# Decoder norm: last bias accumulated by TensorE, silu read from the PSUM bank, slots of stages and transfers laid anew

## The diff under test

`dec_shift` is gone from VectorE. TensorE adds `ln_b` to the scaled values in the bank with one product: the left side is the first column of the identity, broadcast to 128 columns, so that each output row gets row 0 of `ln_b_all`. ScalarE takes silu from the bank or accumulator and writes `g`; it is now the one that waits for the store of the block before and that frees the bank. Nearly all slots of SyncE, GpSimd, ScalarE, TensorE and VectorE have other values, of which the diff below keeps the decoder's.

```diff
-POOL_DEC_SCALE = (30.6875, 33.4375)
+POOL_DEC_SCALE = (31.8125, 33.75)
-ACT_DEC_SILU = (39.6875, 34.75)
-ACT_DEC_SQUARE = (28.625, 31.125)
+ACT_DEC_SILU = (31.75, 34.8125)
+ACT_DEC_SQUARE = (29.875, 30.625)
-ACT_DEC_SEED = (25.75, 27.625)
+ACT_DEC_SEED = (25.4375, 27.875)
-PE_Y = (17.8125, 21, 23.625, 29.625, 30.8125, 33.0625, 40.3125, 41.5)
+PE_Y = (16.0625, 20.6875, 26.0625, 32.3125, 35.5, 37.9375, 42.5, 43.0625)
-PE_DECODE = (36.25, 40.0625)
+PE_DECODE = (38.9375, 40.25)
+PE_DEC_BIAS = (40.9375, 44.1875)
-DVE_DEC_SCALE = (31.9375, 33.8125)
-DVE_DEC_SHIFT = (32.875, 34.875)
+DVE_DEC_SCALE = (31.0625, 33.5625)
...
             def dec_silu(blk, q):
-                wait_dec_drained(act, blk, q)
-                act.activation(g[:, q, :], g[:, q, :], ACT.Silu).then_inc(g_silu, 1)
+                if not is_first(blk):
+                    act.wait_ge(out_stored, 1 + 16 * QUAD * blk)
+                act.wait_ge(d_biased, 2 * blk + q + 1)
+                ins = act.activation(g[:, q, :], dec_out[q][:, :], ACT.Silu)
+                if q == 0:
+                    drained(ins, "DEC")
+                else:
+                    ins.then_inc(acc_drained, 1)
...
+            def dec_bias(blk, q):
+
+                pe.wait_ge(d_scaled, 2 * blk + q + 1)
+                pe.matmul(dec_out[q][:, :], ident[:, 0:1].to_broadcast([P, P]), ln_b_all[:, :], start=False, stop=True,
+                          skip_group_check=True).then_inc(d_biased, 1)
...
-            def dec_shift(blk, q):
-
-                t = 2 * blk + q
-                if not is_first(blk):
-                    dve.wait_ge(out_stored, 1 + 16 * QUAD * blk)
-                dve.wait_ge(d_scaled, t + 1)
-                ins = dve.tensor_tensor(g[:, q, :], dec_out[q][:, :], ln_b_all[:, :], ALU.add)
-                if q == 0:
-                    drained(ins, "DEC")
-                else:
-                    ins.then_inc(acc_drained, 1)
-
             def fin_mul(blk):
                 wait_filled(dve, "OUT", blk)
-                dve.wait_ge(g_silu, 2 * blk + 2)
+                for q in range(2):
+                    wait_dec_drained(dve, blk, q)
```

More of the change, by code:

```diff
@@ L53 @@
 LATE = 16 * 8
[L57 to L62, removed]
-POOL_DEC_SCALE = (30.6875, 33.4375)
-POOL_FIN_SKIP = 4.8125
-POOL_FIN_ADD = (44.4375, 53.9375)
-ACT_PROJ_NORM = -23.5
[L67 to L78, removed]
-ACT_DEC_SILU = (39.6875, 34.75)
-ACT_DEC_SQUARE = (28.625, 31.125)
[L81 to L84, removed]
@@ L85 @@
-ACT_FIN_EVAC = 37.625
-ACT_ACC_SEED = 3.8125
-ACT_OUT_SEED = 38.6875
-ACT_DEC_SEED = (25.75, 27.625)
-PE_Y = (17.8125, 21, 23.625, 29.625, 30.8125, 33.0625, 40.3125, 41.5)
[L90 to L98, removed]
@@ L99 @@
-PE_FOLD = 32.5
-PE_TO_SPIKES = (32.875, 36.1875)
-PE_DECODE = (36.25, 40.0625)
[L102 to L105, removed]
-DVE_DEC_SCALE = (31.9375, 33.8125)
-DVE_DEC_SHIFT = (32.875, 34.875)
-DVE_FIN_MUL = 41.375
-DVE_GATED = (17.75, 18.125, 22.5, 23.1875)
-DVE_FIN_GATE = 35.875
+SP_CHUNK = (-7.3125, 11.1875, 13.625, 14.3125, 19.5625, 22, 24.1875, 24.4375)
+SP_X = -21.9375
+SP_STORE_SCRATCH = -9.1875
@@ new lines @@
+SP_RESIDUAL = (35.25, 55.25)
+SP_STORE_OUT = 56.9375
+POOL_PROJ_SCALE = -22.25
+POOL_DEC_SCALE = (31.8125, 33.75)
+POOL_FIN_SKIP = 0.5625
+POOL_FIN_ADD = (51.8125, 54.6875)
+ACT_PROJ_NORM = -23.5
+ACT_PROJ_EVAC = (-22.8125, -19.3125)
+ACT_PROJ_SEED = (-21.1875, -10.25)
+ACT_PROJ_OUT = (-19.375, -8.3125)
+ACT_Y_SEED = 2.8125
+ACT_SPIKES = (1.875, 3.6875, 4.625, 5.8125)
+ACT_CONTT_COPY = 6.5
+ACT_ROUTE_SIG = 11.6875
+ACT_DUP_COPY = 8.5
+ACT_G_COPY = (15.6875, 15.8125)
+ACT_RELU = (9.8125, 10.8125, 13.6875, 13.75, 14.6875, 14.75, 16.5, 16.5625, 17.625, 17.875, 18.8125, 18.9375, 19.625, 19.75, 20.5625, 20.8125)
@@ new lines @@
+ACT_BOTH_COPY = 23.875
+ACT_SPIKES_AGAIN = (24.5, 24.6875, 26.75, 26.8125)
+ACT_DEC_SILU = (31.75, 34.8125)
+ACT_DEC_SQUARE = (29.875, 30.625)
+ACT_PROJ_SUM = (-31.25, -31.3125)
+ACT_PROJ_MEAN = -30.8125
+ACT_PROJ_SQUARE = (-30.5, -29.3125)
+ACT_PROJ_VAR = -27.1875
+ACT_FIN_EVAC = 38.875
+ACT_ACC_SEED = 3.625
+ACT_OUT_SEED = 39.8125
+ACT_DEC_SEED = (25.4375, 27.875)
+PE_Y = (16.0625, 20.6875, 26.0625, 32.3125, 35.5, 37.9375, 42.5, 43.0625)
+PE_PROJ_TRANSPOSE = (-13.6875, -11.25)
+PE_PROJ_IN = (-9.5, 4.9375)
@@ new lines @@
+PE_ENCODE = (11.3125, 13.25, 14.3125, 14.625)
+PE_CONTROLLER = 15.5625
+PE_ROUTER = 16
+PE_DUP = 16.0625
+PE_G = (28.125, 29.0625)
+PE_UP = (19.75, 24.6875, 26.5625, 30.8125, 32.4375, 33.1875, 33.625, 35)
+PE_DOWN = (23.5, 26.5625, 29.3125, 32.75, 33.5, 34.625, 35.5625, 36.5)
+PE_FOLD = 37.25
+PE_TO_SPIKES = (37.625, 38.125)
+PE_DECODE = (38.9375, 40.25)
+PE_DEC_BIAS = (40.9375, 44.1875)
+PE_FIN_TRANSPOSE = 47.875
+PE_FIN_OUT = 48.625
+DVE_ROUTE = (7.875, 8.75, 9.5625, 10.0625, 10.875, 11.9375)
@@ L113, in build @@
+DVE_ROUTE_GATE = 12.875
+DVE_DEC_SCALE = (31.0625, 33.5625)
+DVE_FIN_MUL = 41.9375
+DVE_GATED = (19.0625, 18.5, 23.375, 22.8125)
+DVE_FIN_GATE = 34.875
 def build(nc, x, w_inT, b_in, A_T, B_T, Cm, Dv, w_outT, b_out, g_norm, W_enc, b_enc, W_s2c, b_s2c,
@@ L277, in build @@
         d_scaled = sem("d_scaled")
-        g_silu = sem("g_silu")
+        d_biased = sem("d_biased")
         t1_ready = sem("t1_ready")
@@ L1068, in between @@
                         decode(blk, q)
+                for q in range(2):
+                    if slot == PE_DEC_BIAS[q]:
+                        dec_bias(blk, q)
                 if slot == PE_FIN_TRANSPOSE:
@@ L1206, in between @@
                         dec_scale(blk, q)
-                    if slot == DVE_DEC_SHIFT[q]:
-                        dec_shift(blk, q)
                 for i in range(PAIRS):
```

## What the kernel has to compute

```python
xn = layernorm(x)                                  # x: (4, 4096, 512) float32
# branch s: a recurrence over every second token, state (4, 512, 64)
x_sub = rmsnorm(xn[:, ::2]) * g_norm
x_proj, gate = split(x_sub @ w_in.T + b_in)
def step(h, xt):
    h = tanh(h * A + xt[:, :, None] * Bm)
    return h, h @ Cm.sum(0) + Dv * xt
s = repeat((scan(step) * silu(gate)) @ w_out.T + b_out, 2)
# branch g: encoder, 8 experts with the best 2 chosen, decoder, layernorm
decoded = sigmoid(expert_out @ W_c2s + b_c2s) @ W_dec + b_dec
mu, var = mean(decoded), var(decoded)
g = silu((decoded - mu) * rsqrt(var + eps) * ln_g + ln_b)
out = x + s * g
```

## Where the time went without the edit

| | before |
|---|---|
| time, median of 3 runs | 5855.55 us |
| the profiled execution's own time | 5877.88 us |
| its span | 5876.1 us |
| busy: PE | 5325.5 us (91%) |
| busy: DVE | 5513.0 us (94%) |
| busy: ACT | 4507.5 us (77%) |
| busy: POOL | 5207.9 us (89%) |
| idle of DVE before L1088, its multiply by A | 213.2 us |
| idle of DVE before L1094, its add of `u` | 74.8 us |
| idle of PE before L921, the experts' first product | 316.3 us |
| chain that ended last: DVE, ACT, PE, issue | 41%, 23%, 13%, 13% |

### One profiled run, no edit

One profiled execution on the slowest core, in us unless ns is written; L12 is line 12 of the kernel. 1 busy time (PEld: TensorE's weight loads), 2 busy tenths in 40 slices (PEclk: granted clock), 3 DMA queues, 4 the chain that ended last, 5 costly groups with the idle time before them and its releaser, 6 DMA issues.

```text
span 5876.1 us, 92602 instructions
## 1 busy us (share of the span) xinstructions
PE 5325.5 (91%) x30564; PEld 2783.5 (47%) x30564; DVE 5513.0 (94%) x9428; ACT 4507.5 (77%) x9558; POOL 5207.9 (89%) x2764
## 2 busy tenths in 40 slices
PE   6999998999999899999998998998999989999897
PEld 3444444444444444444444444444444444444443
DVE  5999999999999999999999999999999999999998
ACT  5778777777787777777877777777777777787785
POOL 4988998989889899999998998998898989999887
PEclk8999999999999999999999999999999999999999
DMA  6454444444544444445444444454454544544543
GB/s 159 110 120 110 115 119 110 115 113 110 121 110 115 114 114 117 112 109 124 110 115 119 110 115 114 114 121 105 115 120 109 118 110 115 120 109 112 124 109 86
DMA packets 158293, 673.68 MB, mean 115 GB/s; under 512 B 45780, under 2 KB 46840, under 8 KB 92280
## 3 DMA queue, kind: packets, MB, share of 16 engines
q1 hardware_dynamic: 157816, 667.76, 48.1%
HBM read 617.26 MB, written 50.33 MB: 114 GB/s over the span
## 4 chain that ended last, share of the span: by engine, by line
DVE 41%; ACT 23%; PE 13%; issue 13%; DMA 5%; SPq 3%; POOL 2%; DVEq 0%; POOLq 0%; ACTq 0%
DVE ps_z L1094 19%; DVE ps_z L1088 16%; ACT h L563 11%; ACT hidden L676 6%; DMA xb<-x_proj_scratch 4%; PE bank L983 4%; PE ps_acc L983 3%; PE bank L921 3%; ACT wide L629 3%; SPq L397 2%; POOL u L497 2%; ACT squares_p L580 1%; DVE g L1137 1%; PE ps_y L831 1%; SPq L408 1%
## 5 line engine op out<-in xcount | busy, mean ns | idle before, releaser
L497 POOL TENSOR_TENSOR u<-xb,bt 128x1024 f32<-128x1024 f32 x2048 | 4805.7, 2362 | 543.7 <-DVE ps_z L1094 270.7
L563 ACT ACTIVATE h<-ps_z 128x512 f32<-128x512 f32 x4096 | 2424.1, 599 | 1098.1 <-DVE ps_z L1094 1058.6
L1088 DVE TENSOR_TENSOR ps_z<-h,ps_A 128x512 f32<-128x512 f32 x4096 | 2669.8, 691 | 213.2 <-ACT h L563 135.1
L1094 DVE TENSOR_TENSOR ps_z<-ps_z,u 128x512 f32<-128x512 f32 x4096 | 2655.5, 691 | 74.8 <-POOL u L497 74.8
L831 PE MATMUL ps_y<-h,c_wide 128*32 128x512 f32 x8192 | 1008.1, 617 | 0.0
L862 PE MATMUL bank<-xnT,w_enc 128*128 128x256 f32 x4096 | 914.9, 383 | 2.2 <-ACT wide L629 2.2
L921 PE MATMUL bank<-contT_both,w 64*128 64x256 f32 x4096 | 609.1, 415 | 316.3 <-ACT hidden L676 264.4
L676 ACT ACTIVATE hidden<-bank,bias_cols 128x256 f32<-128x256 f32 x2048 | 808.9, 477 | 91.1 <-PE bank L921 88.9
L862 PEld LDWEIGHTS bank<-xnT,w_enc 128*128 128x128 f32 x4096 | 768.9, 190 | 176.0 <-issue 53.3
L921 PEld LDWEIGHTS bank<-contT_both,w 64*128 64x128 f32 x4096 | 395.2, 193 | 526.6 <-ACT hidden L676 337.5
L938 PE MATMUL ps_acc<-hidden,w 128*64 128x256 f32 x4096 | 563.2, 396 | 38.4 <-DVE wide L1153 31.6
(11 more groups left out here) (119 smaller groups left out, 3680.6 us busy)
## 6 DMA issues: line engine op xcount, KB each, us to landing
xb<-x_proj_scratch SPq DMA_DIRECT2D x2048, 256.0 KB, 4.8
xbuf<-in_L_attn_x SPq DMA_DIRECT2D x256, 128.0 KB
xres<-in_L_attn_x SPq DMA_DIRECT2D x512, 64.0 KB
out<-g SPq DMA_DIRECT2D x256, 128.0 KB
x_proj_scratch<-xp SPq DMA_DIRECT2D x256, 64.0 KB
w_in<-in_L_attn_w_in SPq DMA_DIRECT2D x1, 2048.0 KB, 8.0
w_enc<-in_L_ffn_W_enc SPq DMA_DIRECT2D x1, 2048.0 KB
w_dec<-in_L_ffn_W_dec SPq DMA_DIRECT2D x1, 2048.0 KB
```

Of the source, the lines that this page charges most:

```text
L497: pool.tensor_tensor(u[:, tau % 2, :, :], xt, bt[:, :, :], ALU.mult).then_inc(u_ready, 1)
L563: act.activation(h[:, tau % RING, f, :], ps_z[:, f, :], ACT.Tanh).then_inc(h_ready, 1)
L1088: dve.tensor_tensor(ps_z[:, f, :], h[:, (tau - 1) % RING, f, :], ps_A[:, f, :], ALU.mult).then_inc(m_done, 1)
L1094: dve.tensor_tensor(ps_z[:, f, :], ps_z[:, f, :], u[:, tau % 2, f, :], ALU.add).then_inc(z_ready, 1)
```

## On the chip

New time over old: 0.9756, so faster.

The kernel after took 5714.0 us (median of 4 runs, 5712.5 to 5714.1) against 5856.1 us before on the same chip: a ratio of 0.9756, with a 95% interval from 0.9739 to 0.9772, so 2.4% or 142 us faster. The prediction said 5798 us, with 5735 us as the lower end.

What follows compares the result with a forecast made beforehand. VectorE was taken to set the pace where the change acts, TensorE from experts to decoder. 5855 us minus 77 for the adds, plus about 15 for ScalarE and 5 for new waits, gave 5798 us, range 5735 to 5855.

Steps and rivals of the forecast that it cites:

- The other slots are laid anew without a change of work; I count them as zero: Slots other than the decoder change's own, on all engines: new places, no change of work; zero, some tens of us either way.
- One add is worth 0.60 us to VectorE, 77 us in all: VectorE's chain around the decoder norm: 128 adds of ln_b removed, 0.60 us each on the chain, 77 us saved.
- 20 us off for ScalarE and new waits: Taken off the 77 us gain: about 15 us for what ScalarE keeps, 5 us for new waits.
- ScalarE would hold the steps: Steps without side work: then held by tanh and ScalarE's own side work, costing 10 to 20 us of the gain.
- A product on TensorE costs 0.46 us, 59 us in all: 128 added 128x512 products on TensorE, 91% busy: about 0.46 us busy each, 59 us in all.
- The products stand where VectorE holds the chain and are mostly hidden: Just after TensorE finishes the decoder: the chain is VectorE's, so most of the products' 59 us should be hidden.
- The silu from the bank costs the same: ScalarE's silu at the decoder's end: reading from a bank and no longer SBUF should cost the same.
- its line of hand-overs: Square, root, scale, product, silu: slot 31.75 leaves little room; a late product holds up the tanh; new waits 5 us.
- The strongest way to the other side: TensorE takes 59 us in full, ScalarE waits about 1 us more per block: about 5900 us; slower by over 0.2%: 0.13.

## Afterwards

### Why the prediction was wrong

The main cause of the gain of 142 us is one transfer's place in SyncE's queue, which issues transfers in order. A block's projected tokens are loaded in eight chunks of four steps, and the store of the next block's tokens stood ahead of the load of chunk 4. The kernel before with nothing but that store moved behind chunk 5 took 5776 us against 5874 us on the same chip, a ratio of 0.9829: 1.7 of the 2.4%. The store waits for an eviction of ScalarE, and all that stands behind it in the queue waits with it, chunk 4 among it. VectorE's wait for `u`, which GpSimd makes from that chunk, fell from 74.8 to 1.0 us. In the kernel after, putting the store back between chunks 3 and 4 alone gave a ratio to the kernel before of 1.0383 and not 0.9756. The other 0.8%, some 46 us, come from the add taken off VectorE, and only together with the new slots.

- "The other slots are laid anew without a change of work; I count them as zero": this step failed, and it is what put the time out of the range. The store's slot alone was worth 98 us, and the other slots decide whether the operation pays or costs. A slot carries no work, but on an engine that works in order it carries every wait that stands ahead of other work. The trace of before had the sign, a wait of GpSimd for the chunk's transfer 64 times, once a block, 254.5 us in all, and the prediction didn't price it.
- One add is worth 0.60 us to VectorE, 77 us in all: right as a size. With the add put back on VectorE in the kernel after, VectorE's busy time is 76 us higher (5525.8 and 5449.9 us). Of this some 46 us reach the time (ratios 0.9835 and 0.9756), near the 57 us that the prediction left after 20 us off for ScalarE and new waits. That is luck in part: the reason it gave, that ScalarE would hold the steps, isn't what shows, as the chain of the kernel after is TensorE's for 75%, and with the old slots the same operation cost time.
- A product on TensorE costs 0.46 us, 59 us in all: wrong by a factor of two. A float32 product shows as two records, and the prediction took the records for products. It is 1.03 us of busy time, 132 us in all.
- The products stand where VectorE holds the chain and are mostly hidden: wrong for the old order of stages. There, with the store moved in both, the operation took the ratio from 0.9829 to 1.0000, as TensorE's idle time stayed at 500 us and its busy time grew by 89 us. In the new order the products are paid for, but not because the chain is VectorE's there: in the block looked at both stand on the chain, 0.87 and 0.86 us. They fill pauses that the new order has just behind the decoder, 138 us with the add on VectorE and 3 us with the products, and TensorE's idle time falls from 519 to 379 us. Paid for or not was decided by the slots that had been counted as zero.
- The silu from the bank costs the same, and its line of hand-overs makes few new waits: right for the kernel after. It took 590 ns on average from a bank or the accumulator against 628 ns in SBUF, and ScalarE waited 3.0 us in all for the products.
- The strongest way to the other side, TensorE taking the products in full with a wait of ScalarE once a block, 5900 us: it did not happen in the kernel after, but something like it, and worse, is what the old slots give. There, with the product ahead of the contractions of the states, the tanh waited for TensorE 2.6 us a block, and the kernel took 6014 us.

### What to carry to other kernels

Read the waits of each queue that works in order, SyncE's transfers too, and ask at each what stands behind it that doesn't need it: a store that waits for late work belongs behind the loads that the next steps need. An operation moved to another engine paid here only where that engine had idle time that the order of its work let it fill, so look for the receiver's pauses where the operation will stand (138 us here, none in the old order), and not only at the giver's saving. And a product should be priced by its own count, not by records of the profile.

### What was not expected of the hardware

TensorE's clock fell after pauses within a kernel that keeps it 91% busy: in the kernel before, a stretch of 2 us with 0.32 us of work was followed by one at 0.92 and one at 0.50, the level of 1.2 GHz. In rows of 2 us from 200 to 5600 us of the span, the clock falls at 40 places in the kernel before, at 14 with the store alone moved, at none in the kernel after, and at 58 in the kernel after with the store put back. In that last one a late transfer costs twice: TensorE stood still for over 4 us behind it and then worked at 0.50. But a better clock alone brought no time here: all new slots with the add on VectorE had a mean clock of 0.996, and the store alone moved had 0.991, at ratios of 0.9835 and 0.9829.
